# Four attention layers on eight cores: new stage orders and PSUM banks, and 25 products of constants on TensorE at 14 waits

## What was changed

Three things change; the arithmetic of the layers does not.

1. `BANK_USES` gives other banks to the stages, and the lists of TensorE, ScalarE, VectorE and GpSimd are in another order.
2. `fill` issues a number of matmuls, given by a new table `FILLER`, behind its wait for the bank and ahead of the stage's other waits. Each multiplies the bf16 identity by 448 columns of bf16 constants and writes into the bank that the stage fills next; the stage's own first matmul starts the bank anew, so nothing is left of them.
3. In `l0_scores`, `fill` moves behind the waits for the constants, which these matmuls read.

```diff
 BANK_USES = {
-    "A0": [("mem", 0, 1), ("s", 0, 1), ("t", 0, 1), ("t", 1, 1), ("mc", 1, 2), ("k1.2", 0, 1), ("c0", 0, 1),
...
+    "A0": [("mem", 0, 1), ("mem", 1, 1), ("s", 1, 1), ("t", 1, 1), ("rope", 0, 1), ("xT", 1, 1), ("qT", 0, 1),
...
+FILL_N = C_ROPE
+FILLER = {("s", 0): 4, ("c0", 0): 2, ("gu0", 0): 2, ("q0.2", 0): 1, ("xT.2", 1): 1, ("s1.2", 0): 1, ("pv1.2", 0): 2,
+          ("t0.2", 1): 1, ("s0.3", 0): 2, ("s1.3", 1): 3, ("wo.3", 0): 1, ("pv0.3", 1): 3, ("x2T.3", 0): 1,
+          ("w10.3", 1): 1}
...
             if before:
                 pe.wait_ge(drained[n], before)
+            for _ in range(FILLER.get((use, g), 0)):
+                nc.tensor.matmul(bank[n][:, 0:FILL_N], bf_masks[:, C_ID:C_ID + P], bf_masks[:, 0:FILL_N], start=True, stop=True)
             return bank[n], filled[n]
...
             def l0_scores(g):
-                ps, done = fill(pe, "s", g)
                 pe.wait_ge(s_load["cst"], 16)
                 pe.wait_ge(s_set["masks"], 1)
+                ps, done = fill(pe, "s", g)
...
             l0_memory(0)
+            l0_scores(0)
             l0_memory(1)
-            l0_scores(0)
+            l0_probs(0)
             l0_scores(1)
```

More of the change, by code:

```diff
@@ L723, in _ @@
             l1_dense(0, 0)
[L724 to L729 removed]
+            m_k(3, 1, 0)
+            l1_dense(0, 1)
+            l1_v(1)
+            l1_pT(1, 0)
+            m_v(3, 1, 1)
+            l1_x2T(0)
+            m_k(2, 1, 0)
+            l1_cq(0)
+            l1_pv(1, 0)
+            l1_cs(0, 1)
             l1_pT(1, 1)
[L731 to L732 removed]
+            l1_cs(0, 0)
             l1_pv(1, 1)
[L734 removed]
             l1_dense(1, 0)
[L736 removed]
+            m_k(2, 0, 1)
             l1_dense(1, 1)
[L738 to L739 removed]
+            l1_cpT(0, 1)
             m_k(3, 1, 1)
[L741 to L748 removed]
+            l1_cpT(0, 0)
+            l1_cpv(0, 1)
+            m_k(3, 0, 0)
+            l1_cpv(0, 0)
+            l1_x2T(1)
+            l1_cd(0)
+            l1_cq(1)
+            m_v(3, 0, 1)
             l1_cs(1, 0)
+            l1_x3T(0)
             l1_cs(1, 1)
[L751 to L753 removed]
             l1_gu(0, 0)
             l1_cpT(1, 0)
+            l1_gu(0, 1)
             l1_cpT(1, 1)
[L757 removed]
             l1_cpv(1, 0)
@@ L764, in _ @@
             l1_x3T(1)
-            m_v(3, 1, 0)
+            m_v(3, 0, 0)
             l1_down(0, 2)
@@ L773, in _ @@
             l1_down(1, 2)
+            m_q(2, 0, 0)
             m_q(2, 0, 1)
-            m_q(2, 0, 0)
-            m_k(3, 0, 1)
             m_xT(2, 1)
@@ L779, in _ @@
             m_s(2, 0, 0)
+            m_q(2, 1, 0)
             m_q(2, 1, 1)
-            m_q(2, 1, 0)
             m_pT(2, 0, 1)
+            m_s(2, 1, 0)
+            m_pT(2, 0, 0)
             m_s(2, 1, 1)
-            m_pT(2, 0, 0)
-            m_s(2, 1, 0)
             m_pv(2, 0, 0)
             m_pv(2, 0, 1)
+            m_pT(2, 1, 0)
             m_wo(2, 0, 0)
-            m_pT(2, 1, 0)
+            m_pT(2, 1, 1)
             m_wo(2, 0, 1)
-            m_pT(2, 1, 1)
             m_pv(2, 1, 0)
             m_pv(2, 1, 1)
+            m_wo(2, 1, 0)
             m_x2T(2, 0)
-            m_wo(2, 1, 0)
             m_wo(2, 1, 1)
@@ L806, in _ @@
             m_w2(2, 1, 1)
+            m_q(3, 0, 0)
             m_q(3, 0, 1)
-            m_q(3, 0, 0)
             m_xT(3, 1)
+            m_s(3, 0, 1)
             m_s(3, 0, 0)
-            m_s(3, 0, 1)
             m_q(3, 1, 0)
             m_q(3, 1, 1)
+            m_pT(3, 0, 1)
             m_s(3, 1, 1)
@@ L1050, in _ @@
             l1_squares(0, 0)
+            l1_rows(0, 0)
+            m_v(2, 0, 1)
             l0_tanh(1)
-            l1_rows(0, 0)
+            m_k(2, 1, 1)
+            m_v(2, 0, 0)
             l0_squares(1)
             m_v(2, 1, 1)
-            l1_ckv(1)
             l1_squares(1, 0)
             l1_rows(1, 0)
+            l1_v(0)
             l1_qT(0)
-            l1_v(0)
-            m_k(2, 1, 1)
             l1_ckv(0)
             l1_s(0, 0)
+            l1_qT(1)
+            l1_ckv(1)
@@ L1063, in _ @@
             l1_s(0, 1)
             l1_pT(0, 0)
+            m_k(3, 0, 1)
             l1_pv(0, 0)
-            l1_qT(1)
-            m_v(2, 0, 1)
-            m_v(2, 0, 0)
             l1_pT(0, 1)
+            m_v(3, 1, 0)
             l1_s(1, 0)
+            w_high(2, 0)
             l1_pv(0, 1)
             l1_s(1, 1)
+            m_k(3, 1, 0)
             l1_squares(0, 1)
+            l1_v(1)
+            l1_rows(0, 1)
+            m_v(2, 1, 0)
+            l1_x2T(0)
             l1_pT(1, 0)
-            l1_rows(0, 1)
@@ L1096, in _ @@
-            l1_cpv(0, 1)
-            l1_cpv(0, 0)
-            m_v(3, 0, 1)
-            l1_cq(1)
-            m_v(2, 1, 0)
-            l1_squares(0, 2)
-            w_high(2, 3)
-            l1_rows(0, 2)
-            l1_cs(1, 0)
-            l1_x3T(0)
+            l1_cq(0)
+            l1_pv(1, 0)
+            w_high(2, 1)
+            m_k(2, 0, 0)
+            w_high(2, 2)
+            l1_pT(1, 1)
+            l1_cs(0, 1)
+            l1_pv(1, 1)
+            l1_cs(0, 0)
+            w_high(2, 3)
@@ L1106, in _ @@
+            w_high(2, 4)
+            m_k(2, 1, 0)
+            l1_cpT(0, 1)
+            m_v(3, 1, 1)
+            l1_squares(1, 1)
+            l1_cpT(0, 0)
+            l1_cpv(0, 1)
+            l1_rows(1, 1)
+            l1_cpv(0, 0)
+            l1_x2T(1)
+            l1_squares(0, 2)
+            l1_cq(1)
+            l1_rows(0, 2)
+            l1_x3T(0)
+            m_k(3, 0, 0)
+            l1_cs(1, 0)
+            m_k(2, 0, 1)
             l1_cs(1, 1)
-            w_high(2, 4)
+            l1_tanh(0, 0)
@@ L1181, in _ @@
             m_gelu(2, 1, 1)
+            w_high(3, 6)
+            w_high(3, 7)
+            m_xT(3, 0)
+            m_q(3, 0, 0)
+            m_rows(3, 1, 0)
+            m_q(3, 0, 1)
+            m_xT(3, 1)
             w_high(3, 8)
-            m_xT(3, 0)
+            m_s(3, 0, 1)
+            m_q(3, 1, 0)
+            m_s(3, 0, 0)
+            m_q(3, 1, 1)
             w_high(3, 9)
+            m_pT(3, 0, 1)
             w_high(3, 10)
-            m_q(3, 0, 1)
-            m_rows(3, 1, 0)
-            m_q(3, 0, 0)
-            m_xT(3, 1)
-            m_s(3, 0, 0)
-            m_q(3, 1, 0)
-            m_q(3, 1, 1)
-            m_s(3, 0, 1)
-            m_s(3, 1, 1)
-            m_pT(3, 0, 1)
             m_pT(3, 0, 0)
-            m_s(3, 1, 0)
-            m_pv(3, 0, 0)
             w_high(3, 11)
             w_high(3, 12)
+            m_pv(3, 0, 0)
+            m_s(3, 1, 0)
             m_pv(3, 0, 1)
+            m_s(3, 1, 1)
+            w_high(3, 13)
             m_pT(3, 1, 0)
             m_pT(3, 1, 1)
-            w_high(3, 13)
             w_high(3, 14)
+            w_high(3, 15)
             m_pv(3, 1, 0)
@@ L1541, in _ @@
             l1_gu(1, 0)
+            l1_gu(1, 1)
             l1_h(1, 0)
-            l1_gu(1, 1)
             l1_h(1, 1)
```

263 lines of the change are left out of this document (108 added, 155 removed), and 43 rows, old and new, of the table BANK_USES.

## What the kernel has to compute

```python
# layer 0: memory fusion with a gate
mem = ctx @ W_mem.T;  attn = softmax(x @ mem.T / 16);  mc = attn @ mem
x = rmsnorm(x + sigmoid([x, mc] @ W_gate.T + b_gate) * mc) * norm_w
# layer 1: two experts; a token takes "v" or "l" (vm from the mask of its neighbours)
h = rms_norm(x);  qkv = where(vm, h @ v_qkv, h @ l_qkv);  q, k = rotary(q, k)
ctx1 = softmax(q k' / 4, causal) v                    # 16 heads of 16
x += where(vm, ctx1 @ v_dense, ctx1 @ l_dense)
x += (softmax((rms_norm(x) @ cq_w) ck') cv) @ cdense_w  # 16 heads of 8, over ctx
x += where(vm, silu(h @ v_gate) * (h @ v_up) @ v_down, the same with l)   # 688 inner
# layers 2 and 3: cross attention over ctx (16 heads of 64) and a gelu block of 1024
q = layernorm(x) @ Wq / 8;  k, v = split(ctx @ Wkv)
x += tanh(attn_gate) * (softmax(where(mask, q k', -inf)) v) @ Wo
x += tanh(ff_gate) * gelu(layernorm(x) @ W1) @ W2
```

## The kernel as it stood

| | |
|---|---|
| 3 runs | 196.3, 196.4, 196.92 us; median 196.4 |
| the profiled execution | 196.44 us |
| its spans, cores 0 to 7 | 194.5, 193.5, 194.7, 190.0, 189.6, 194.3, 193.5, 192.9 us |
| PE busy, core 2 | 173.0 us (89%), 2030 matmuls |
| DVE, ACT, POOL busy | 105.5 (54%), 112.6 (58%), 75.6 us (39%) |
| chain that ended last | PE 67%, ACT 10%, DVE 8%, issue 8%, POOL 4%, DMA 1% |

### Profiler output for the unedited kernel

How to read it: one execution, slowest core, us unless ns; L and a number is a source line. 1 busy time by engine, 2 the same in 40 slices (tenths; PEclk the granted TensorE clock), 3 DMA queues, 4 the chain that set the end, 5 groups by cost and what they waited for, 6 DMA issues and landing times.

```text
span 194.7 us, 5108 instructions; the slowest of 8 cores (189.6 to 194.7 us)
## 1 busy us (share of the span) xinstructions
PE 173.0 (89%) x2030; PEld 135.8 (70%) x2030; DVE 105.5 (54%) x238; ACT 112.6 (58%) x334; POOL 75.6 (39%) x88
## 2 busy tenths in 40 slices
PE   2899999999999889999999969788899885997894
PEld 2677677765837469947958849578788665886793
DVE  0212957977748564845554644447545648426532
ACT  2413364648797883751545847668875398456640
POOL 0001620811698587666006208029754300423300
PEclk9969999999999969999999995599999999589999
DMA  7899999996000000000000899400000000000001
GB/s 123 255 339 320 337 341 344 314 342 242 3 0 0 3 0 3 2 2 3 3 2 0 268 276 338 202 3 0 3 2 3 3 0 3 0 3 0 3 0 56
DMA packets 4263, 20.17 MB, mean 104 GB/s; under 512 B 720, under 2 KB 1808, under 8 KB 2320
## 3 DMA queue, kind: packets, MB, share of 16 engines
q1 hardware_dynamic: 4240, 19.85, 31.5%
HBM read 19.59 MB, written 0.26 MB: 102 GB/s over the span
## 4 chain that ended last, share of the span: by engine, by line
PE 67%; ACT 10%; DVE 8%; issue 8%; POOL 4%; DMA 1%; SPq 0%; ACTq 0%; DVEq 0%; POOLq 0%
PE bank_B L351 18%; PE bank_D L351 13%; PE bank_A L351 11%; ACT bank_B L917 4%; PE bank_C L351 3%; PE bank_B L631 2%; PE bank_B L442 2%; POOL wA L1639 2%; PE bank_D L649 2%; PE bank_B L473 2%; PE bank_A L649 2%; PE bank_B L649 2%; ACT pT L1003 1%; DVE bank_A L1292 1%; DMA w<-in_w_mem 1%
## 5 line engine op out<-in xcount | busy, mean ns | idle before, releaser
L1639 POOL TENSOR_TENSOR wA<-wA 128x512 f16<-128x512 f32 x34 | 39.4, 1174 | 37.8 <-ACT wA L842 28.7
L1639 POOL TENSOR_TENSOR wB<-wB 128x512 f16<-128x512 f32 x16 | 18.6, 1174 | 1.4 <-ACT wB L842 1.4
L1610 POOL TENSOR_TENSOR stats<-stats,neghalf 128x1 f32<-128x1 f32 x8 | 4.5, 558 | 31.5 <-ACT pT L858 31.5
L1645 POOL TENSOR_TENSOR stats<-stats,neghalf 128x1 f32<-128x1 f32 x8 | 4.4, 551 | 29.0 <-DVE stats L1229 29.0
L351 PEld LDWEIGHTS bank_D<-k,wA 128*128 128x128 f16 x192 | 10.9, 98 | 0.7 <-issue 0.5
L842 ACT ACTIVATE wA<-wA 128x512 f16<-128x512 f32 x16 | 9.6, 624 | 3.2 <-DMA wA<-in_w 2.7
L351 PE MATMUL bank_D<-k,wA 128*128 128x128 f16 x192 | 11.4, 219 | 0.0
L1409 DVE CAST wA<-wA 128x512 f16<-128x512 f32 x18 | 10.1, 580 | 2.4 <-POOL wA L1639 2.4
L842 ACT ACTIVATE wB<-wB 128x512 f16<-128x512 f32 x16 | 9.9, 634 | 0.0
L917 ACT ACTIVATE bank_C<-bank_C,mx 128x64 f32<-128x64 f32 x32 | 9.4, 311 | 0.1
L351 PE MATMUL bank_B<-wA,at 128*128 128x256 f16 (+1 forms) x52 | 8.1, 301 | 0.8 <-DVE at L1452 0.8
(11 more groups left out here) (308 smaller groups left out, 456.2 us busy)
## 6 DMA issues: line engine op xcount, KB each, us to landing
wA<-in_w SPq DMA_DIRECT2D x7, 1024.0 KB, 17.3
wB<-in_w SPq DMA_DIRECT2D x6, 1024.0 KB, 23.2
wA<-in_w SPq DMA_DIRECT2D x2, 1536.0 KB, 20.6
wA<-in_w SPq DMA_DIRECT2D x1, 768.0 KB, 17.5
w<-in_w_gate SPq DMA_DIRECT2D x1, 512.0 KB, 6.5
par<-in_params SPq DMA_DIRECT2D x1, 269.0 KB, 7.1
...
```

The lines of the kernel that those rows point to most:

```text
L1610: nc.gpsimd.tensor_tensor(stats[g][:, 9:10], stats[g][:, 6:7], neghalf[:], ALU.pow).then_inc(sems["r"], 1)
L1639: nc.gpsimd.tensor_tensor(lo, loaded_chunk(n, i), hi, ALU.subtract).then_inc(s_split[n], 1)
L1645: nc.gpsimd.tensor_tensor(stats[g][:, 9:10], stats[g][:, 8:9], neghalf[:], ALU.pow).then_inc(sM[g]["r"], 1)
```

## Measured

The kernel now needs 2.9% less time.

The changed kernel takes 192.45 us (median of four runs: 190.38, 191.43, 193.47, 194.17) against 196.66 us (four runs, 196.3 to 197.0) beside it: ratio 0.9708 [0.9649, 0.9766]. The forecast was 190.5 us, 186 to 197. In a later set of runs it took 191.06 to 196.26 us, median 194.87, against a median of 196.59. Over its eight runs the median is 193.8 us, 1.4% less than before, so 0.9708 is the better half of what the runs show. Its runs differ by 2 to 3%, those of the kernel before by 0.4% in the first set and up to 1.4% in later ones. The ratios use fast runs alone (no die slower than the other, within 1.5% of the kernel's fastest; here two of the first four), and the mean spans leave out three executions above 210 us (two of the kernel before, one of `w3_in_halves`), in which at least two cores showed a mean clock of 0.80 to 0.85.

A forecast was written before the change was run, and what follows sets the result against it. PE, slowed by low-clock stretches after short waits, was taken as the bound. From 194.7 us: -8.0 + 2.1 - 1.5 + 1.5 + 0 = 188.8, plus 1.7 around the span, gives 190.5 us; own range 188 to 193.5, wide range 186 to 197.

The forecast's parts named there:

- Clock: Low-clock stretches around PE's waits: constant products there leave 6.8 us low on the slowest core; -8.0 us.
- Order: Moved stages around cross attention and layer 2: later starts regained by filling waits; 0 us, ends -1.5 and +1.5.
- Constants: 25 added products, first scores to layer 3: 13 hidden, eight cost 1.5 us, four at first scores 0.6; +2.1 us.
- Issue: Layer-2 value products: releasing the last 1 MB of `w2` earlier, near 88 us, cuts PE's issue stalls; -1.5 us.
- New wait: ACT waits for `w3`'s first part ahead of layer 2's first exponentials, which start late; +1.5 us, ends -0.5 and +5.
- Rival 2: Whole kernel: constants don't hold the clock, which falls as before on a longer path; 198.5 us, chance 0.15.
- Rival 3: Ahead of layer 2's exponentials: `w3`'s first part lands after 10.65 us, ACT stands for 6 us; 199.2 us, chance 0.07.
- Rival 4: Whole die: denser work on eight cores slows PE to 13/16 of its clock; 230 us, chance 0.01.

The follow-up runs named there:

- w3_in_halves: Changed kernel, with SP holding the last two of `w3`'s four parts until a layer-2 value product is done: 192.63 us, ratio 0.977.
- warm start: Changed kernel, with ten products of a preset tile first and the four start constants from that tile, before the masks' wait: 189.68 us, ratio 0.9661.

## Review

### Why the prediction was right, and where it was wrong

The time was 192.45 us for 190.5, within its own range of 188 to 193.5; the later set, with 194.87, lies outside that range and inside the wide one of 186 to 197. The slowest span of the profiled execution, 188.6 us for 188.8, is luck: over the eight runs the slowest spans go from 188.6 to 194.5. What the prediction had right is the size of the clock's share and the two places in layer 2; which part of the change brings the clock back it had wrong, and the start it left out. Its steps:

- **Clock, -8.0: size right, agent wrong.** Low time after 30 us fell by 15.8 us on average over the cores, 7.9 us by half; on the slowest core 3.4 us were left where I had taken 6.8. But the prediction gave all of it to the constants. By half of the low time they did 1.6 us in the old orders and 3.0 in the new ones; the orders alone did 4.9.
- **Order, 0 (-1.5 to +1.5): the step that failed.** Behind the first xT the orders alone are 161.8 us against 167.7: -5.9 us. Of these, 4.9 are the low time just named, and the rest is no more than the term for issue, below, so beside the clock the orders are worth the 0 that I gave them. I had looked for waits on the path and for exposed stages, and not asked what a moved wait does to the clock, although I had read that it costs more than itself. `l1_gu(0, 0)` came at 71.2 to 74.0 us over the cores for 71 to 72.5.
- **Constants, +2.1.** I put the 21 behind the start at 1.5 us. They cost about 1.4, as 161.8 - 160.2 = 1.6 us were won where 6.0 us less low time should give 3.0. Not all that I called hidden are: behind the three of `s1.3` and the one of `t0.2` PE has no idle time on cores 0, 1, 2, 5 and 6. The four at the start, +0.6, have the wrong sign: they give about 1.6 us of mean span.
- **Issue, -1.5.** Issue idle, which stood on all eight cores before, fell by 2.2 of 2.7 us, the stage to `wo` by 0.8. It is not gone on five cores, 0.27 to 1.3 us, where I had said none. That it needs the transfers was argued there and is now shown by `w3_in_halves`; that instructions are what comes late is borne out by its fixed place in PE's code, but no view shows the fetch itself. The Trainium skill ("Runtime: NRT & Kernel Launch", Instruction fetch mechanics) calls a block crossing "mostly hidden". If the stall is one, it was hidden here with 2 MB on the way and up to 1.5 us open with 4.
- **New wait, +1.5.** Landing 6.8 us for 6.4, wait 1.63 for 1.7 on core 0, and a wait at all on half of the cores. Its price in the stage is 0.7 us on average, since PE had scores to make, and taking it away brought the stall back.
- **The start was no term.** The prediction says nothing of TensorE's rate ahead of 11 us, where the clock column reads 1.00. With `l0_memory(1)` behind the scores, the masks are waited for sooner. The start is on average 0.7 to 1.7 us longer and varies by 6 us. The median lies 2 us above the forecast, and the warm start took 1.9 us of mean span out again; the long start, with 0.4 us more in the stage ahead, is also why `m_xT(2, 1)` came at 106.66 us on core 0 and not at 103 to 105.5.

Rival 2 (constants don't hold the clock) is what the old orders do with them. Rival 3 was 1 MB away, though it cost 196.78 us and not 199.2. Rival 4 is not borne out: all fourteen traces record only 1.00 and 0.50.
